# Splitting the expert weights by pairs of experts, four activations in flight, and other step orders in a fused attention and expert kernel

### Which function is being tuned?

```
h = concat(ssm_kernel(x), txt)                      # (16, 384, 256); 256 image rows, 128 text rows
h = h + attention(layernorm(h))                     # 16 heads of 16; own layernorm at its end
n = layernorm(h)
shared = einsum(gelu(einsum(n, shared_up)), shared_down)          # 2 experts of width 128
gate = top 4 of softmax(n @ router_w.T), others 0                 # 16 experts
routed = einsum(gelu(einsum(n, routed_up)) * gate, routed_down)
return h + shared + routed
```

### Which lines change?

The low part of the up weights is made for two experts at a time, so that an up product waits only for its own pair (and a down product for its own pair of down weights). The activation ring and the gate ring grow from three to four buffers; the activations move onto the score rows of batch 0, the high and low transposed inputs of batch 1 onto those of batch 1, and the gates onto the projected q and k. The up products take any of five PSUM places named in the list, not two in turn. All five lists have another order.

```diff
-WPIECE = 512
-UP_PIECES = WLARGE // WPIECE
+TWO = 2
+UP_PIECES = NEXP // TWO
+WPIECE = WLARGE // UP_PIECES
...
 PE_STEPS = spelled("""
...
-    s3.0:0 warm1 s4.0:2 q0.1:3 s5.0:1 v0.1:0 s6.0:2 mT0.0:3 s7.0:1 k0.1:0 s8.0:2 q1.1:3 s9.0:1 k1.1:2 st0.0:0
-    s10.0:1 warm2 s11.0:0 st1.0:1 s12.0:2 st2.0:1 s13.0:0 av0.0 s14.0:2 st3.0:1 mT1.0:3 s15.0:0 st4.0:1 s16.0:2
...
+    warm1 s3.0:1 s4.0:0 q0.1:3 s5.0:2 s6.0:1 warm1 v0.1:0 mT0.0:2 s7.0:1 s8.0:2 k0.1:3 s9.0:1 warm1 s10.0:2 warm1
+    st0.0:1 s11.0:0 warm1 s12.0:2 st1.0:1 k1.1:3 s13.0:0 s14.0:1 st2.0:2 av0.0 st3.0:0 s15.0:2 mT1.0:3 st4.0:1
+    s0.1:0 av1.0 s1.1:2 st5.0:1 s16.0:0 q1.1:3 s17.0:1 st6.0:2 s18.0:0 st7.0:1 s19.0:2 av2.0 st8.0:0 s2.1:1 mT2.0:3
...
-    st17.1:2 av7.1 st18.1:0 st19.1:1 av8.1 hT0.0:2 st20.1:0 av9.1 st21.1:1 o2.1:3 st22.1:0 lT0.0:2 st23.1:1 av10.1
-    logit0.0:3 av11.1 o3.1:3 F0.0 gT0.0:1 F1.0 gb0.0 oT0.1:1 F2.0 F3.0 Down0.0 wo0.1:1 Down1.0 F4.0 Down2.0 F5.0 Down3.0
...
+    st17.1:2 av7.1 st18.1:1 o1.1:3 st19.1:0 av8.1 st20.1:1 hT0.0:0 st21.1:2 av9.1 o2.1:3 st22.1:1 st23.1:2 lT0.0:0
+    F0.0:3 logit0.0:2 av10.1 av11.1 F1.0:1 F2.0:0 gT0.0:3 F3.0:1 o3.1:3 Down0.0:2 gb0.0:1 oT0.1:0 Down1.0 F4.0:1
...
 ACT_STEPS = spelled("""
-    zero0.0 zero1.0 xT0.0 xT1.0 q0.0 k0.0 q1.0 k1.0 up_high0.0 zero0.1 up_high1.0 xT0.1 up_high2.0 zero1.1
-    up_high3.0 xT1.1 up_high4.0 exp0.0 q0.1 up_high5.0 up_high6.0 up_high7.0 up_high8.0 mh0.0 k0.1 q1.1 k1.1 st0.0
...
+    zero0.0 xT1.0 xT0.0 q0.0 k0.0 up_high0.0 q1.0 k1.0 zero1.0 xT1.1 up_high1.0 xT0.1 zero0.1 q0.1 exp0.0 mh0.0
+    zero1.1 k0.1 st0.0 up_high2.0 st1.0 k1.1 st2.0 up_high3.0 st3.0 mh1.0 st4.0 st5.0 q1.1 st6.0 st7.0 oc0.0
...
 SP_STEPS = spelled("""
-    k0.0 k1.0 mT0.0 k0.1 k1.1 mT1.0 mT2.0 mT3.0 mT0.1 mT1.1 mT2.1 mT3.1 gT0.0 load1.0 load2.0 load3.0
...
+    k0.0 mT0.0 k1.0 k0.1 mT1.0 k1.1 mT2.0 mT3.0 mT0.1 mT1.1 mT2.1 mT3.1 gT0.0 load1.0 load2.0 load3.0 load4.0
...
-ROUND, SIDE = 3, 3
+ROUND, SIDE, AV = 3, 3, 4
...
-        RING, GATE_RING = 3, 3
+        RING, GATE_RING = 4, 4
         with ExitStack() as early:
             QK = [sb(f"QK{b}", [P, PAIRS, 2, TOK], f32r, early) for b in (1, 0)][::-1]
+        hT1 = tuple(sb(f"hT_{part}1", [P, KT, TOK], f32r)[:, :, :] for part in "hl")
+        sb("rest_of_QK1", [P, 2 * PAIRS - 2 * KT, TOK])
         act_h, act_l = (sb(f"act_{part}", [P, RING, TOK], f32r) for part in "hl")
...
+        gates = [part[:, :, :].bitcast(f32) for pair in qk for part in pair]
...
-                        part = slice(n * WPIECE, (n + 1) * WPIECE)
-                        act.activation(up_flat[0][:, part], up_raw[:, part], ACT.Copy).then_inc(large_high, 1)
+                        act.activation(two_up(up_flat[0], n), two_up(up_raw, n), ACT.Copy).then_inc(large_high, 1)
...
                         if n < UP_PIECES:
                             pool.wait_ge(large_high, n + 1)
-                        low_part(pool, flat, piece * WPIECE, (piece + 1) * WPIECE).then_inc(large_split, 1)
+                            high, lower, raw = (two_up(z, n) for z in up_flat)
+                            ins = pool.tensor_tensor(lower, raw, high.bitcast(f32), ALU.subtract)
...
-                    if u == 0:
-
-                        pe.wait_ge(large_split, 2 * UP_PIECES)
-                        pe.wait_ge(ot_copied, BATCH * STEPS // NT)
-                    elif u == 1:
-                        pe.wait_ge(place_drained[SIDE], 2 * PLACE_USES[SIDE])
-                    if u >= 2:
-                        pe.wait_ge(gelu_done, u - 1)
+                    if b == 0:
+                        pe.wait_ge(large_split, SPLIT_BY[n // TWO])
+                    free("F", n, b)
...
```

More of the change, by code:

```diff
@@ L89 @@
[L89 to L93, removed]
@@ L99 @@
-    Down7.1 F11.1 Down8.1 F12.1 Down9.1 F13.1 Down10.1 F14.1 Down11.1 F15.1 Down12.1 F16.1 Down13.1 F17.1 Down14.1
+    warm8 xT1.0:3 xT0.0:2 warm4 q0.0:1 k0.0:3 k1.0:0 q1.0:2 v0.0:1 xT1.1:3 warm1 s0.0:2 xT0.1:0 s1.0:1 warm1 s2.0:2
+    warm1 s3.0:1 s4.0:0 q0.1:3 s5.0:2 s6.0:1 warm1 v0.1:0 mT0.0:2 s7.0:1 s8.0:2 k0.1:3 s9.0:1 warm1 s10.0:2 warm1
+    st0.0:1 s11.0:0 warm1 s12.0:2 st1.0:1 k1.1:3 s13.0:0 s14.0:1 st2.0:2 av0.0 st3.0:0 s15.0:2 mT1.0:3 st4.0:1
+    s0.1:0 av1.0 s1.1:2 st5.0:1 s16.0:0 q1.1:3 s17.0:1 st6.0:2 s18.0:0 st7.0:1 s19.0:2 av2.0 st8.0:0 s2.1:1 mT2.0:3
@@ new lines @@
+    s20.0:2 s3.1:0 st9.0:1 av3.0 s21.0:2 s22.0:1 st10.0:0 av4.0 s4.1:2 st11.0:0 s23.0:1 o0.0:3 s5.1:0 st12.0:2 av5.0
+    st13.0:1 s6.1:0 st14.0:1 s7.1:2 st15.0:0 mT3.0:3 s8.1:1 s9.1:2 av6.0 st16.0:0 s10.1:1 av7.0 st17.0:2 s11.1:0
+    o1.0:3 st18.0:1 s12.1:2 st19.0:0 av8.0 s13.1:2 st20.0:1 mT0.1:3 s14.1:0 st21.0:1 s15.1:2 av9.0 s16.1:0 st22.0:1
+    o2.0:3 st23.0:2 av10.0 s17.1:0 s18.1:1 st0.1:2 mT1.1:3 av11.0 st1.1:0 s19.1:2 st2.1:1 o3.0:3 s20.1:0 st3.1:2
+    av0.1 st4.1:1 s21.1:0 av1.1 st5.1:1 oT0.0:2 s22.1:0 st6.1:1 av2.1 st7.1:0 st8.1:1 s23.1:2 mT2.1:3 wo0.0:0
@@ new lines @@
+    st9.1:2 st10.1:1 av3.1 mT3.1:0 st11.1:2 av4.1 st12.1:1 o0.1:3 st13.1:2 av5.1 st14.1:0 st15.1:2 av6.1 st16.1:0
+    st17.1:2 av7.1 st18.1:1 o1.1:3 st19.1:0 av8.1 st20.1:1 hT0.0:0 st21.1:2 av9.1 o2.1:3 st22.1:1 st23.1:2 lT0.0:0
+    F0.0:3 logit0.0:2 av10.1 av11.1 F1.0:1 F2.0:0 gT0.0:3 F3.0:1 o3.1:3 Down0.0:2 gb0.0:1 oT0.1:0 Down1.0 F4.0:1
+    F5.0:3 wo0.1:0 Down2.0 Down3.0 F6.0:3 F7.0:0 Down4.0 F8.0:3 F9.0:4 Down5.0 Down6.0 F10.0:4 Down7.0 F11.0:1
+    Down8.0 F12.0:4 hT0.1:1 F13.0:0 Down9.0 F14.0:3 Down10.0 lT0.1:1 F15.0:0 logit0.1:1 Down11.0 F16.0:4 Down12.0
@@ L100 @@
+    Down13.0 F17.0:0 F0.1:4 Down14.0 gT0.1:0 F1.1:3 Down15.0 Down16.0 F2.1:1 Down17.0 F3.1:1 F4.1:4 Down0.1:0
+    Down1.1 F5.1:3 F6.1:1 Down2.1 F7.1:4 Down3.1 F8.1:1 Down4.1 Down5.1 Down6.1 F9.1:3 Down7.1 F10.1:2 F11.1:4
+    Down8.1 F12.1:2 Down9.1 F13.1:3 F14.1:1 Down10.1 F15.1:4 Down11.1 F16.1:3 Down12.1 F17.1:4 Down13.1 Down14.1
     Down15.1 Down16.1 Down17.1
@@ L109 @@
[L109 to L113, removed]
@@ L114 @@
-    gelu11.1 hi11.1 gelu12.1 hi12.1 gelu13.1 hi13.1 gelu14.1 hi14.1 gelu15.1 hi15.1 gelu16.1 hi16.1 gelu17.1 hi17.1
+    zero0.0 xT1.0 xT0.0 q0.0 k0.0 up_high0.0 q1.0 k1.0 zero1.0 xT1.1 up_high1.0 xT0.1 zero0.1 q0.1 exp0.0 mh0.0
+    zero1.1 k0.1 st0.0 up_high2.0 st1.0 k1.1 st2.0 up_high3.0 st3.0 mh1.0 st4.0 st5.0 q1.1 st6.0 st7.0 oc0.0
+    up_high4.0 st8.0 mh2.0 st9.0 st10.0 st11.0 st12.0 st13.0 oc1.0 st14.0 mh3.0 st15.0 st16.0 up_high5.0 st17.0
+    st18.0 st19.0 oc2.0 st20.0 mh0.1 st21.0 st22.0 st23.0 st0.1 mh1.1 oc3.0 st1.1 st2.1 st3.1 st4.1 st5.1 oT0.0
@@ new lines @@
+    st6.1 st7.1 oc0.1 mh2.1 st8.1 st9.1 st10.1 mh3.1 st11.1 st12.1 st13.1 oc1.1 st14.1 st15.1 st16.1 st17.1 st18.1
+    st19.1 oc2.1 st20.1 hT0.0 st21.1 st22.1 st23.1 lT0.0 up_high6.0 logit0.0 gelu0.0 hi0.0 gelu1.0 oc3.1 hi1.0
+    gelu2.0 gelu3.0 hi2.0 oT0.1 hi3.0 up_high7.0 gelu4.0 gelu5.0 hi4.0 hi5.0 gelu6.0 hi6.0 gelu7.0 gelu8.0 hi7.0
+    gelu9.0 hi8.0 gelu10.0 gelu11.0 hi9.0 hi10.0 gelu12.0 hT0.1 gelu13.0 up_high8.0 gelu14.0 hi11.0 hi12.0 lT0.1
+    hi13.0 gelu15.0 hi14.0 logit0.1 gelu16.0 hi15.0 gelu17.0 hi16.0 gelu0.1 hi17.0 gelu1.1 gelu2.1 hi0.1 hi1.1
@@ L115 @@
+    gelu3.1 gelu4.1 hi2.1 hi3.1 hi4.1 gelu5.1 hi5.1 gelu6.1 gelu7.1 hi6.1 gelu8.1 hi7.1 gelu9.1 hi8.1 hi9.1 gelu10.1
+    gelu11.1 hi10.1 gelu12.1 gelu13.1 hi11.1 hi12.1 gelu14.1 hi13.1 hi14.1 gelu15.1 hi15.1 gelu16.1 gelu17.1 hi16.1
+    hi17.1
 """)
 DVE_STEPS = spelled("""
-    ln10.0 pos0.0 wql0.0 xT0.0 xT1.0 ln10.1 q0.0 k0.0 pos0.1 q1.0 k1.0 v0.0 xT0.1 s0.0 s1.0 s2.0 xT1.1 s3.0 s4.0 s5.0 q0.1
-    ms0.0 v0.1 s6.0 s7.0 s8.0 k0.1 s9.0 q1.1 s10.0 k1.1 s11.0 s12.0 ms1.0 s13.0 s14.0 s15.0 s16.0 s17.0 ms2.0 s18.0
@@ L120 @@
[L120 to L124, removed]
@@ L125 @@
-    mul17.0 mul2.1 fend0.0 mul3.1 mul4.1 mul5.1 mul6.1 mul7.1 mul8.1 mul9.1 mul10.1 mul11.1 mul12.1 mul13.1 mul14.1
-    mul15.1 mul16.1 mul17.1 fend0.1
+    ln10.0 pos0.0 wql0.0 xT1.0 xT0.0 ln10.1 q0.0 k0.0 pos0.1 q1.0 k1.0 v0.0 xT1.1 s0.0 s1.0 xT0.1 s2.0 s3.0 s4.0
+    s5.0 q0.1 ms0.0 s6.0 v0.1 s7.0 s8.0 s9.0 k0.1 s10.0 s11.0 s12.0 ms1.0 s13.0 k1.1 s14.0 s15.0 s0.1 s1.1 s16.0
+    s17.0 q1.1 s18.0 ms2.0 s19.0 s2.1 s20.0 s3.1 s21.0 s22.0 s4.1 s23.0 s5.1 div0.0 s6.1 ms3.0 s7.1 ms0.1 s8.1 s9.1
+    s10.1 s11.1 s12.1 div1.0 s13.1 s14.1 s15.1 ms1.1 s16.1 div2.0 s17.1 s18.1 s19.1 s20.1 ms2.1 div3.0 s21.1 s22.1
@@ new lines @@
+    oT0.0 s23.1 ms3.1 wo0.0 ln_mean0.0 ln_y0.0 div0.1 ln_h20.0 ln_stats0.0 ln_out0.0 div1.1 hT0.0 div2.1 logit0.0
+    choose0.0 gT0.0 div3.1 mul2.0 mul3.0 oT0.1 mul4.0 mul5.0 wo0.1 ln_mean0.1 mul6.0 ln_y0.1 mul7.0 mul8.0 ln_h20.1
+    ln_stats0.1 mul9.0 ln_out0.1 mul10.0 mul11.0 hT0.1 mul12.0 mul13.0 mul14.0 logit0.1 choose0.1 mul15.0 mul16.0
+    gT0.1 mul17.0 mul2.1 mul3.1 fend0.0 mul4.1 mul5.1 mul6.1 mul7.1 mul8.1 mul9.1 mul10.1 mul11.1 mul12.1 mul13.1
+    mul14.1 mul15.1 mul16.1 mul17.1 fend0.1
@@ L127 @@
 """)
 POOL_STEPS = spelled("""
[L130 to L134, removed]
```

(109 more changed lines are left out.)

9 lines of the change are left out of this document (removed).

### What did one profiled run look like?

How to read it: one execution, slowest core, us unless ns; L and a number is a source line. 1 busy time by engine, 2 the same in 40 slices (tenths; PEclk the granted TensorE clock), 3 DMA queues, 4 the chain that set the end, 5 groups by cost and what they waited for, 6 DMA issues and landing times.

```text
span 240.1 us, 4643 instructions; the slowest of 8 cores (239.2 to 240.2 us)
## 1 busy us (share of the span) xinstructions
PE 180.2 (75%) x1693; PEld 137.1 (57%) x1693; DVE 164.1 (68%) x425; ACT 133.9 (56%) x205; POOL 115.8 (48%) x147
## 2 busy tenths in 40 slices
PE   0000000557999988898989989899999999999994
PEld 0000000545785743343435534599989999999994
DVE  1999999998989899999995773539864423222221
ACT  5333989006289456666679587553457554454440
POOL 6000599994997607456620110153742545544441
PEclk9999999985799999999999999999999999999999
DMA  1999700000072190000000000060252062442201
GB/s 35 292 323 339 246 3 0 4 5 3 1 293 101 50 336 14 5 2 3 5 2 3 2 1 3 4 172 29 66 131 68 4 160 64 107 131 68 66 0 66
DMA packets 8053, 19.26 MB, mean 80 GB/s; under 512 B 1152, under 2 KB 4960, under 8 KB 7648
## 3 DMA queue, kind: packets, MB, share of 16 engines
q1 hardware_dynamic: 7520, 18.42, 25.4%
q10 hardware_dynamic: 512, 0.56, 0.6%
HBM read 13.32 MB, written 0.84 MB: 59 GB/s over the span
## 4 chain that ended last, share of the span: by engine, by line
PE 53%; DVE 12%; ACT 4%; issue 3%; POOL 1%; DMA 1%; SPq 1%; ACTq 0%; DVEq 0%
PE ring L1248 9%; PE ring L1181 7%; PE ring L1183 6%; PE ring L1182 6%; PE av_ps L1265 5%; ACT probs L883 3%; PE side L1181 3%; DVE m_neg L1053 3%; PE side L1182 3%; PE side L1183 3%; PE av_ps L1182 2%; PE av_ps L1183 2%; PE av_ps L1181 2%; DVE h L1013 1%; DVE xa L1003 1%
## 5 line engine op out<-in xcount | busy, mean ns | idle before, releaser
L1128 POOL TENSOR_TENSOR act_l<-gated,act_h 128x384 fp32r<-128x384 f32 x36 | 37.0, 1029 | 51.0 <-ACT act_h L836 51.0
L1053 DVE TENSOR_REDUCE m_neg<-ring 128x2 f32<-128x768 f32 x48 | 44.3, 952 | 3.6 <-PE ring L1248 2.5
L883 ACT ACTIVATE probs<-ring 128x768 f32<-128x768 f32 x48 | 37.9, 809 | 14.7 <-PE ring L1248 11.0
L664 PE MATMUL kps<-GR,ZR 128*32 128x32 f32 x256 | 7.2, 233 | 47.4 <-POOL GI L631 43.5
L937 DVE TENSOR_TENSOR gated<-gated,gates 128x384 f32<-128x384 f32 x30 | 18.0, 601 | 34.3 <-ACT gated L825 34.0
L1248 PE MATMUL ring<-QK 64*128 64x384 f32 x192 | 34.2, 410 | 4.1 <-ACT probs L883 2.6
L664 PEld LDWEIGHTS kps<-GR,ZR 128*32 128x32 f32 x256 | 6.4, 145 | 47.8 <-issue 42.3
L1248 PEld LDWEIGHTS ring<-QK 64*128 64x128 f32 x192 | 16.4, 183 | 28.4 <-issue 12.5
L1181 PE MATMUL ring<-dn_h,act_h 128*128 128x256 f32 x108 | 30.6, 283 | 0.1
L1182 PE MATMUL ring<-dn_l,act_h 128*128 128x256 f32 x108 | 30.4, 281 | 0.0
L1183 PE MATMUL ring<-dn_h,act_l 128*128 128x256 f32 x108 | 30.4, 281 | 0.0
(11 more groups left out here) (250 smaller groups left out, 455.3 us busy)
## 6 DMA issues: line engine op xcount, KB each, us to landing
gates<-gate_dram SPq DMA_DIRECT2D x15, 384.0 KB, 4.3
up_raw<-in_w_up SPq DMA_DIRECT2D x1, 2304.0 KB, 17.7
dn_raw<-in_w_down SPq DMA_DIRECT2D x1, 2304.0 KB, 23.0
QK<-qk_h SPq DMA_DIRECT2D x8, 192.0 KB, 2.7
QK<-qk_h SPq DMA_DIRECT2D x4, 384.0 KB, 2.9
QK<-qk_l SPq DMA_DIRECT2D x8, 192.0 KB, 2.8
ws_raw<-in_w_small SPq DMA_DIRECT2D x1, 1040.0 KB, 10.9
row_b<-in_rows ACTq DMA_DIRECT2D x1, 512.0 KB, 7.6
```

The source lines that it names most:

```text
L883: read(act.activation(probs[:, r % NP], psum(what, n, b).rearrange("p (e n) -> p e n", e=2)[:, :, 0:TOK], ACT.Exp), what, n, b, 2)
L1053: read(dve.tensor_reduce(m_neg[b][:, n // NT // PART, n % NT, :, n // NT % PART], psum(what, n, b).rearrange("p (e n) -> p e n", e=2)[:, : ...
L1128: pool.tensor_tensor(act_l[:, u % 3, :], gated[:, u % 3, :], act_h[:, u % 3, :].bitcast(f32), ALU.subtract).then_inc(lo_done, 1)
```

### What were the times without the change?

| | |
|---|---|
| time, median of 3 runs | 242.15 us (242.05 to 242.76) |
| span of the profiled execution, slowest of 8 cores | 240.1 us (239.2 to 240.2) |
| TensorE matmul, busy | 180.2 us, 75% of the span |
| VectorE, busy | 164.1 us, 68% |
| ScalarE, busy | 133.9 us, 56% |
| GpSimd, busy | 115.8 us, 48% |
| 48 row maxima on VectorE | 44.3 us, 952 ns each |
| 48 exponentials on ScalarE | 37.9 us, 809 ns each |
| a store of low q or k rows, 192 KB | 2.8 us from issue to landing |

### Did it help?

New time over old: 0.9929, so faster.

The changed kernel takes 241.04 us (median of 6 runs, lowest 239.75), the kernel before beside it 242.43 us; the ratio is 0.9929, 95% interval 0.9909 to 0.9948. By the ratio that is 1.7 us less, where 1.2 us were forecast, and 241.04 us lies in the range given.

The account below looks back on a forecast made before the run. The prediction took the expert stage as bound by TensorE's own products, leaving gains only before it. Its terms, -0.4 - 1.5 - 1.3 + 2.0 = -1.2 us, gave 240.9 us, range 238.4 to 244.2.

Parts of the forecast that it names:

- deeper buffers: Expert stage and before: four activations, five PSUM places and finer waits on the low weights together save 0.4 us.
- The first up product ahead of the last weighted sums: Ahead of the experts: F0.0 no longer stands behind the wait for the copied heads; 1.5 us saved.
- Earlier exponentials: Attention: first exponentials no longer behind the second batch's q1 and k1 copies on ScalarE; half of 2.6 us waits, 1.3 us saved.
- Late rows for s12.0: Attention: first batch's second-half q and k rows, stored behind its first maxima, are readable at about 88.6 us; 2.0 us lost.

### Why the prediction came out right, and which of its steps did not

The kernel became faster by 1.7 us (ratio 0.9929), because the new orders save 4.8 us, most of it idle time of TensorE in attention and ahead of the experts, and two moved transfers on SyncE's list give 3.1 us of it back. The number behind this: with the stores of q and k rows and one gate load put back where they had been, and the other orders and buffers as changed, the kernel took 237.70 us, ratio 0.9801.

**The expert stage is bound by TensorE, so deeper buffers bring little: right, and even the little was too much.** 0.4 us had been set down for four activations, five PSUM places and finer waits on the weights. With the new buffers and waits under the old orders, the up products still in two places, the ratio was 0.9996 (0.9982 to 1.0010): nothing measurable. No run tried the five places by themselves.

**The first up product ahead of the last weighted sums saves 1.5 us: right.** In the kernel with both transfers put back, the up product put back behind the sums cost 1.4 us. It fills two waits on ScalarE, 0.7 us for the copied heads, which the prediction had read from the profile, and 0.8 us for the copied logits.

**Earlier exponentials save 1.3 us: right, as far as it could be measured.** With the projections q1 and k1 of the second batch again ahead of the first scores by key, and both transfers put back, the first exponential went from 82.85 to about 85 us, TensorE's wait for probabilities from 0.9 to 2.3 us, and the two cores that kept the full clock ended 1.0 to 1.5 us later. The kernel lost 1.2 us by the ratios, in which a fall of the clock on five other cores has a part.

**Late rows for s12.0, the first score step that reads the second half of the first batch's q and k rows, give back 2.0 us: right in sign and place, off in how.** The prediction had the rows land at 88.6 us and the maximum of s12.0 come no earlier than before, with two projections left over behind it. For this it took the old time of the maxima, and the five stores of the second batch's rows, issued in 3.93 us with a wait of 0.4 us for a copy among them; the five that moved took 3.17 us. The maxima were in fact stored at 79.19 us instead of 81.05 us, the rows landed at 84.9 us, and the maximum came at 85.52 us instead of in the pair from 87.46 us. The loss was a plain gap on TensorE, 1.42 us, and a second cost that the prediction did not have: behind the gap the granted clock fell to 1.2 GHz on five of eight cores, and the products there followed at 0.32 us instead of 0.18 us. With the rows stored first, both went, and the kernel gained 2.4 us. With the gap left but filled with idle products, the clock held and 1.0 us of the 2.4 came back. So the loss is 1.4 us for the gap and about 1.0 us for the clock, the second less sure, since the intervals just overlap. The Trainium skill's "TensorE: Matmul & The Clock Gate" (What's actually happening) says that a hardware monitor sets the clock by how busy the array has been; the filled gap agrees, clock 1.00 against 0.72 to 0.78 from 86 to 92 us. Why three cores keep their clock over the same gap no run here shows.

**What was missed on the losing side: 0.7 us.** The third gate load of the second batch had been put behind the output store of the first, which waits for that batch's last product. On the slowest core the load was issued at 203.1 us and landed 7.6 us later, and TensorE waited 1.34 us behind it. With the load put back too, which moves its issue to 194.8 us on the same core, the wait vanished on all cores and the ratio fell from 0.9831 to 0.9801; the intervals overlap, so 0.7 us is a rough size.

**What was missed on the winning side: about 2.1 us**, which is 4.8 less 0.1, 1.4 and 1.2 us. On cores with the full clock TensorE's idle time from 70 to 184 us fell from 7.3 to 3.8 us; core 0 before, and core 3 with both transfers put back:

```profile
70.00:184.00 114.00, 106.72 (x746) 66.67 (x745) 85.88 (x189) 73.66 (x120) 46.63 (x46) 1.00 0.18 57
```

```profile
70.00:184.00 114.00, 110.18 (x778) 71.72 (x779) 88.34 (x191) 75.88 (x124) 48.65 (x47) 1.00 0.18 58
```

Of these 3.5 us the first up product put back returns 1.5 us as idle time and the projections put back 0.8 us, which leaves 1.2 us. The remaining 0.9 us lie in no wait. A likely part of it is that scores stand alone less often. In the step lists 21 score steps stood alone between other kinds of work and 14 do now. What a lone one costs is seen on core 0 after the change:

```profile
86.36 0.79 PE L1263 MATMUL ring<-QK 64*128 64x384 f32 x6
87.08 0.85 PE L1280 MATMUL av_ps<-probs,v_aug 128*32 128x384 f32 x8
...
141.36 0.44 PE L1263 MATMUL ring<-QK 64*128 64x384 f32 x2
141.73 0.85 PE L1280 MATMUL av_ps<-probs,v_aug 128*32 128x384 f32 x8
```

Three steps together hold TensorE for 0.72 us, one alone for 0.37 us, so each further one takes about 0.18 us and a lone one 0.19 us more than that; 7 x 0.19 = 1.3 us by this estimate. The Trainium skill's "TensorEngine Tiling (Array Packing)" (Key Properties) says that a change of tiling mode drains TensorE; these rows agree as far as they go, since the scores use 64 rows of the array and their neighbours 128. No run separated this part, so it is argued and not shown.

The sum as measured: 4.8 us gained, less 2.4 and 0.7 us, is 1.7 us. The forecast, 3.2 us less 2.0 us, had each side about a third too small, and the errors cancelled in part: that the forecast time comes within 0.1 us of the measured median is in part luck.
